# Count stage of a four-layer graph network: PSUM addresses and register fetches worked out one stride ahead

## The edit

The addresses of a stride's two clearing matmuls and eight matmuls are worked out together, in the middle of the stride before, between its fourth and fifth matmul. The fetch of 28 words moves with them, from the start of every third stride to the middle of the stride before it. Those of stride 0 stay ahead of the loop.

```diff
-                for j in range(s.strides):
+                fetched = {}
+
+                def addresses(j):
                     if j % AHEAD == 0:
                         at = j // AHEAD * c.words
-                        fetched = k.values(ENGINE.PE, words, at, at + c.words, last_slot)
-                    place = fetched[j % AHEAD * STRIDE:(j % AHEAD + 1) * STRIDE]
-                    ahead = fetched[AHEAD * STRIDE + j % AHEAD].with_bounds(min_val=0, max_val=(PAIRS - 1) * 1024)
+                        fetched[j // AHEAD] = k.values(ENGINE.PE, words, at, at + c.words, last_slot)
+                    values = fetched[j // AHEAD]
+                    place = values[j % AHEAD * STRIDE:(j % AHEAD + 1) * STRIDE]
+                    ahead = values[AHEAD * STRIDE + j % AHEAD].with_bounds(min_val=0, max_val=(PAIRS - 1) * 1024)
+                    to_clear = [flat[:, 512 * i + 511:][:, bass.ds(ahead, 1)] for i in range(2)]
+                    to = [flat[:, bass.ds(at, cols)] for at in place]
+                    for at in to_clear + to:
+                        e.lower_ap(at)
+                    if (j + 1) % AHEAD == 0:
+                        fetched.pop(j // AHEAD)
+                    return to_clear, to
+                following = addresses(0)
+                for j in range(s.strides):
+                    to_clear, to = following
                     if j >= 2:
                         e.wait_ge(copied.sem, copied.at(j - 1))
-                    for i in range(2):
-                        clear(flat[:, 512 * i + 511:][:, bass.ds(ahead, 1)])
+                    for bank in to_clear:
+                        clear(bank)
                     if j % per == 0:
                         e.wait_ge(hots.sem, hots.at(2 * (j // per) + 2))
                     for i in range(j * STRIDE, min(s.csteps, (j + 1) * STRIDE)):
+                        if i % STRIDE == STRIDE // 2 and j + 1 < s.strides:
+                            following = addresses(j + 1)
                         hot = (slice(None), i // keep % ring, i % keep // 2, slice(None), i % 2)
-                        last = e.matmul(flat[:, bass.ds(place[i - j * STRIDE], cols)], lows[hot], keys[hot], start=False, stop=True,
+                        last = e.matmul(to[i - j * STRIDE], lows[hot], keys[hot], start=False, stop=True,
                                         skip_group_check=True)
                     last.then_inc(*counted.up())
```

## The computation

```python
edge_index = jnp.stack([src, dst])
h = jnp.maximum(_layernorm(x, axis=-1), 0.0)
x = x + _L0_gnn_ref(h, edge_index, ...)      # segment_sum(messages, dst), then a GRU cell and a norm
h = jnp.maximum(_layernorm(x, axis=-1), 0.0)
x = x + _L1_gnn_ref(h, edge_index)           # three times segment_sum(x[src], dst) / counts
h = jnp.maximum(_layernorm(x, axis=-1), 0.0)
x = x + _L2_gnn_ref(h, src, dst, ...)        # segment_sum(feat[src], dst) / deg, then an MLP
h = jnp.maximum(_layernorm(x, axis=-1), 0.0)
x = x + _L3_gnn_ref(h, edge_index, edge_attr_32, ...)   # attention over edges, feed forward
```

## The kernel as it stood

| what | us |
|---|---|
| median of 3 runs | 2239.63 |
| span of the profiled execution | 2234.5 |
| TensorE busy over the span | 1911.7 |
| VectorE busy | 1236.5 |
| ScalarE busy | 1080.3 |
| first and last matmul of the count stage (start) | 78.9, 415.3 |
| matmuls of the count stage (line 763), busy, x1431 | 202.1 |
| its two clearing matmuls per stride (line 741), busy, x366 | 57.2 |
| its readouts on ScalarE (line 770), busy, x181 | 181.3 |
| its one-hots of sources on VectorE (line 726), busy, x90 | 109.6 |

### One profiled run, no edit

How to read it: one execution, slowest core, us unless ns; L and a number is a source line. 1 busy time by engine, 2 the same in 40 slices (tenths; PEclk the granted TensorE clock), 3 DMA queues, 4 the chain that set the end, 5 groups by cost and what they waited for, 6 DMA issues and landing times. The chain is left out here.

```text
span 2234.5 us, 37102 instructions
## 1 busy us (share of the span) xinstructions
PE 1911.7 (86%) x11265; PEld 1332.3 (60%) x11265; DVE 1236.5 (55%) x2729; ACT 1080.3 (48%) x2477; POOL 871.6 (39%) x884
## 2 busy tenths in 40 slices
PE   4566666899889999967899999999999999898866
PEld 2455555655578887734466666666666666665544
DVE  4766666577744242466545545545555545555575
ACT  0355565677355333431345455545555545546435
POOL 1000000000000000037777777777777777777300
PEclk9555555699999999978999999999999999999877
DMA  2100000000124100033333333333333333333111
GB/s 71 61 1 1 1 1 1 8 0 0 29 75 128 41 1 6 1 88 89 93 94 97 87 95 96 88 99 94 88 98 93 89 94 94 86 100 89 43 34 29
DMA packets 132412, 133.33 MB, mean 60 GB/s; under 512 B 28969, under 2 KB 102274, under 8 KB 132226
## 3 DMA queue, kind: packets, MB, share of 16 engines
q1 hardware_dynamic: 104450, 73.76, 11.4%
q0 software_dynamic: 27776, 57.20, 10.3%
HBM read 126.05 MB, written 4.82 MB: 59 GB/s over the span
## 5 line engine op out<-in xcount | busy, mean ns | idle before, releaser
L2156 POOL DMA_INDIRECT rows<-x_l,src x856 | 848.2, 991 | 278.7 <-issue 253.3
L2353 DVE TENSOR_TENSOR bent<-psum,bent 128x512 f32<-128x512 f32 x214 | 147.7, 690 | 315.3 <-ACT bent L2280 315.0
L2280 ACT ACTIVATE bent<-psum 128x512 f32<-128x512 f32 x214 | 126.4, 591 | 398.5 <-PE psum L2183 376.2
L2240 PEld LDWEIGHTS psum<-both,node_hot 128*128 128x128 f32 x1712 | 233.4, 200 | 108.0 <-issue 102.1
L2183 PE MATMUL psum<-ident,rows 128*128 128x128 f32 x1712 | 245.8, 289 | 40.4 <-DMA rows<-x_l,src 39.0
L2240 PE MATMUL psum<-both,node_hot 128*128 128x144 f32 x1712 | 271.9, 307 | 2.8 <-DVE acc L2444 2.1
L770 ACT ACTIVATE counts<-psum (+1 forms) x181 | 181.3, 1002 | 176.3 <-PE psum L763 112.2
L2183 PEld LDWEIGHTS psum<-ident,rows 128*128 128x128 f32 x1712 | 218.9, 199 | 75.2 <-DMA rows<-x_l,src 66.0
L2307 ACT ACTIVATE apart<-iota,rel 128x128 bf16<-128x128 f32 x828 | 262.3, 388 | 0.1
L2177 PE MATMUL psum<-edges,w_e 32*128 32x512 f32 x428 | 242.1, 645 | 0.0
L1146 POOL TENSOR_TENSOR ht<-ht,mix_rows 128x512 f32<-128x512 f32 (+1 forms) x7 | 7.8, 1149 | 588.1 <-ACT mix_rows L1187 588.1
(11 more groups left out here) (343 smaller groups left out, 2405.9 us busy)
## 6 DMA issues: line engine op xcount, KB each, us to landing
rel_row<-e_rel_rows SPq DMA_DIRECT2D x107, 256.0 KB, 3.5
edges<-edge_t SPq DMA_DIRECT2D x428, 32.0 KB
rows<-x_l,src POOLq DMA_INDIRECT x856
edge_part<-edge_t SPq DMA_DIRECT2D x40, 320.0 KB, 3.1
ht<-x SPq DMA_DIRECT2D x6, 256.0 KB, 2.8
new<-e_new_before SPq DMA_DIRECT2D x12, 128.0 KB
new<-e_new_behind SPq DMA_DIRECT2D x12, 128.0 KB
x_l<-rows SPq DMA_DIRECT2D x4, 320.0 KB
```

What stands on the lines that cost most here:

```text
L2156: e.indirect_dma_start(rows[:, g % ring, j * ROW:(j + 1) * ROW], None, k.xl, bass.IndirectOffsetOnAxis(ap=src[:, at:at + 1], axis=0)).then ...
L2240: final = e.matmul(to, near_hot[:, at, j, :], both[:, at, j, :], start=j % 2 == 0, stop=j % 2 == 1)
L2353: e.tensor_tensor(bent[:, g % 3, :], z_banks[g % 3], bent[:, g % 3, :], ALU.max).then_inc(*leaky.up())
```

## On the chip

The edit saved 2.9% of the run time.

| | before | after |
|---|---|---|
| median, us | 2239.70 | 2172.78 (2165.57 to 2178.58) |
| ratio to before, 95% interval | | 0.9706 (0.9684 to 0.9729) |
| profiled execution: its own time, span | not given, 2234.5 | 2178.27, 2176.5 |
| count stage, first to last matmul's start | 78.9 to 415.3: 336.4 | 79.0 to 343.9: 264.9 |

The count stage is 71.5 us shorter. The spans of the two profiled executions differ by 58.0 us, so 13.5 us of that went again behind the count stage, where nothing was changed: 10.6 us of them in the attention stage (its row gathers start over 1117.6 us, from 913.8 to 2031.4, against 1107.0 before, from 985.4 to 2092.4). The granted clock dipped a little more there (0.97 to 0.99 in the four windows of 200 us from 1110 to 1910 us, against 0.97 to 1.00 in those from 1182 to 1982 before).

What follows compares the result with a forecast made beforehand. The prediction took TensorE's instruction stream to bound the count stage. It counted zero for the moved fetch and 6 to 29 us, middle 17, for fused addresses, giving 2223 us from 2239.70, range 2204 to 2244.

Steps and rivals of the forecast that it cites:

- what bounds: Count stage: TensorE's instruction stream sets the pace, 5.57 us for three strides, about 332 us for 179 strides.
- moving the fetch alone: Fetch moved into the middle of a stride: still 60 times 1.87 us in the same in-order stream, counted as zero gain.
- the price of the addresses: TensorE's address instructions, 398 ns of a 1210 ns stride: fusing them saves 6 to 29 us, middle 17 us.
- slack: ScalarE's readouts in the count stage: 1.00 us each plus 0.35 us wait, 4.1 us for three, so not limiting.
- the cap: Floor of a count-stage stride: ten weight loads at 105 ns, 1.05 us, allowing no more than about 29 us gain.

## Looking back

### Why the prediction was wrong

The main cause of the measured outcome: TensorE's sequencer works out addresses in four register instructions a stride instead of ten, standing together instead of one ahead of each matmul, and each such instruction had cost it two and a half to three times what is recorded (115 ns for 37, 129 for 51). With this alone, addresses and fetch at the head of their own stride, the kernel took 2146.5 us, ratio 0.9591, 92 us faster, all of it in the count stage (244.3 us for 336.4). The other half of the change, doing it a stride early with the fetch in the middle, gave 26 of these back, and 67 were left. The change as a whole took 2172.78 us; 20.6 of the 26 us are in the count stage, and where the others went is open.

**Right: what bounds, and that moving the fetch alone gives nothing.** The prediction said that TensorE's instruction stream sets the pace in the kernel before, 5.57 us for three strides, and that the fetch in the middle of a stride is worth zero. With the fetch alone moved the kernel took 2238.53 us, with single addresses all a stride ahead 2240.12, against 2239 before. That the trace puts the idle time at the fetch down to ScalarE was rightly set aside: it was the fetch of 1.87 us.

**Failed: the price of the addresses, "A stride spends 8 x 37 + 2 x 51 = 398 ns on them".** This added up the recorded times and put the gain at 161 ns a stride at most, 29 us, and 17 us in the middle. The recorded times fell by 116 ns a stride, within what it gave (36 to 161); what they leave out was the gain. The starts in the trace were there to be read: a register instruction of 37 ns was followed by its weight load after 87 ns and by the next register instruction after 115. Each thus took 78 ns beyond its record, with the issue of one weight load and matmul in them, and ten of them 398 + 780 = 1178 ns (1188 by the starts, as two of the eight are recorded at 42 ns), nearly the whole stride of 1.21 us. In the built programs an address of a matmul is two register operations and one of a clearing matmul three, 22 in a stride; the prediction left open whether 37 ns held one or two. Together and fused, they are four instructions of six, six, six and four, which take 133, 132, 133 and, with 58 ns behind the last, 118 ns: 516. With addresses at the head of their stride, a stride without a fetch then costs the sequencer 566 ns from one first register instruction to the next (206.703 to 207.269 us), so that all ten pairs of weight load and matmul take it only about 50 ns.

**Two parts of that gain.** With ten instructions still, but standing together at the head of their stride, the kernel took 2207.42 us: 30 us less than before. One instruction behind another costs 58 ns beyond its record, and one with a weight load and a matmul between costs 78; ten times 20, less the 50 for the pairs, are 150 ns a stride, 27 us. Fusing the ten into four in that place gave 61 us more. At 988 - 516 = 472 ns a stride (ten together, four together) it would have been 84 us; ScalarE, with a readout every 1.36 us, became the limit first, at 4.08 us for three strides. The prediction had read its 4.1 us for three as slack, which it was only while TensorE took 5.57. ScalarE pays the same kind of price: of the 0.35 us between two of its readouts, 0.27 pass from the start of the first of three register instructions (88, 35 and 43 ns recorded) to the readout, in 173 of 180 cases with four fused instructions at the head of the stride. Taking these out of its path was not tried.

**Failed: the cap, "ten weight loads at 105 ns, 1.05 us, allows no more than about 29 us".** The changed kernel runs a stride in 0.89 us at the same granted clock of 0.50, the lower of 1.2 and 2.4 GHz. Its weight loads start 106 ns apart, those around the clearing matmuls closer (28 to 70 ns), and weight loads recorded at up to 150 ns overlap. A recorded length is no pitch. The cap also counted strides without the fetch: once the sequencer is ahead, the array still starts matmuls until 0.58 us after the fetch has begun (205.81 to 206.39 us), and the third stride fell by 0.52 us where the others fell by 0.32. Two sums that both ended at 29 us, this one and the one on recorded times, left the range to end at 2204.

**Not foreseen: what the early place costs.** The prediction put the fetch's new place at zero. With addresses fused it was not zero. The fetch in the middle of a stride splits it; its last four matmuls stand behind 1.87 us of fetch and 0.57 us of address work. The readout that they release follows 0.91 us after they resume (208.25 to 209.16 us) and takes 1.01. Three strides later the first matmuls wait for that readout, and the next fetch stands behind them: 59 of the 60 fetches began 63 to 65 ns after the end of a readout. From the trace of the changed kernel, in us:

```
readout 204.742 to 205.749, fetch 205.813 to 207.682, weight load 208.247, readout 209.157 to 210.164, fetch 210.227
```

The sum, 1.87 + 0.57 + 0.91 + 1.01 + 0.06 = 4.42 us, is the distance from fetch to fetch (median 4.42). With the fetch and the address work behind it four matmuls later, behind its stride, this loop was cut: fetches came 4.08 us apart (median), none sooner than 95 ns after a readout's end, and the kernel took 2148.76 us. That the wait holds the fetch is read from these times; whether it does so in the sequencer or through a full queue was not tried.

The Trainium skill, in Perfetto Trace Analysis, section Sequencer-only Instruction (DRAIN, etc), puts the recorded time of an instruction that the sequencer handles alone between the start and the end of its execution, with decoding ahead of it and a further step behind it until the sequencer is ready. The traces agree: 58 ns lie between the record's end and the next register instruction's start.

### What to carry to other kernels

Price a sequencer's instructions by the distance between starts, not by recorded times: small register instructions between matmuls can set the pace though the profile's busy times leave them out. Let address work stand together so that it is fused (check in the trace that it was), then ask which engine is next, here ScalarE at 1.36 us a stride. A long blocking step such as a register fetch belonged behind the last matmul that another engine waits for here, not in the middle of that work.

### What the runs showed of the hardware

- A register instruction on TensorE's sequencer held it for its recorded 37 to 74 ns and mostly 58 or 59 ns more when another one followed, 78 ns more when one weight load and matmul stood between, the same in all kernels here.
- Register instructions that hold six operations by the built programs are recorded at 74 ns, those with four at 60, with three at 51, with two at 37 or 42.
- The sequencer passes weight loads and matmuls on far faster than the array takes them (about 50 ns for ten pairs, against strides of 0.89 us): with addresses at the head of their stride it began the fetch with ten pairs, twenty such instructions, still to start, the last of them 0.83 us later (medians of 60 fetches). The Trainium skill, in TensorE: Matmul & The Clock Gate, section "Architectural detail: the array is 16× 32×32, not 1× 128×128", gives TensorE a queue of 64; this agrees so far, and no run here shows its end.
- A fetch of 28 words took 1.87 us on TensorE; ScalarE's of 8 words took 0.55 us (median). That is 66 ns a word between the two, if both engines fetch alike, which was not tried.
